# Pooled sums with the probabilities as stationary operand, in a vision-tower kernel on one core

## The chip, the core and the metric

The kernel runs on one core of one Trainium2 chip. The core has five engines that run their own instruction streams: TensorE (PE in the profile, with its weight loads shown apart as PEld), VectorE (DVE), ScalarE (ACT), GpSimd (POOL) and SyncE (SP, here only a queue that starts transfers). They meet through semaphores. The metric is the time of one execution on the device, in microseconds (us); lower is better.

## The reference, cut to what matters

The input holds 16 images of 64 channels by 64 by 64 pixels. A token stage turns each image into 64 tokens, one for every window of 8 by 8 pixels; an attention layer, a memory layer with product-key search, a differential attention layer and a feed-forward layer follow. The change lies in the token stage, which for one window is:

```python
q = window mean                      # 1 x 64
qp, kp, vp = q @ Wq.T + bq, kv @ Wk.T + bk, kv @ Wv.T + bv     # kv: 64 pixels x 64 channels, 8 heads of 8
attn = softmax(qp . kp / sqrt(8))    # 8 heads x 64 pixels
ctx = attn @ vp                      # 64
out = q + ctx @ Wo.T + bo
```

The kernel does not form `vp`. Since each head's probabilities add up to one, it sums the pixels themselves under the probabilities (64 channels for every head, the "pooled sums"), multiplies those sums by `Wv` and takes from each head its own 8 rows.

In the memory layer each token fetches 128 rows of a table of keys and values; the rows' numbers come out of the search. That is 16 x 64 tokens x 128 rows in all.

## The kernel before

**Pairs.** Two images make a pair, which fills the 128 partitions; there are 8 pairs. For each pair there are four parts: `front` (token stage, first attention, and the key scores that the search starts from), `search` (top-k search on VectorE, which ends in 128 row numbers per token), `gather` on GpSimd (128 indirect transfers per pair, 8 chunks of 16, line 462), and `rows` with `back` (the fetched rows are summed on TensorE at line 608, then the remaining layers).

**Order.** Every engine's order is written out by hand. A part is a generator, and `in_turns` takes one turn of each part after another; a `yield` ends a turn. Pair 0 goes first alone: `front(0)`, then `search(0, 0)` for the first half of its rows, then `search(0, 1)`. The first gather starts once the first half's row numbers are there. `front(1)` runs together with `rows(0)`; `search(1)` and `front(2)` follow; then a loop of 5 passes runs `front(i + 2)`, `search(i + 1)`, `back(i - 1)` and `rows(i)` in turns; the last two pairs' `back` parts come after it. The GpSimd stream holds nothing but gathers: before a pair's first chunk it waits for the row numbers (`s_idx`) and copies them (lines 447 and 454), and before each chunk it waits until TensorE has summed the same chunk of the pair before (`s_gu`).

**The lines around the change**, in `front` on TensorE:
- line 503: scores. The queries times keys, 32 columns of them, are stationary, 128 pixels stream past, and the output goes to one quarter (32 partitions) of a PSUM bank; 16 matmuls for each half of the pair.
- line 510: the probabilities `prob_a` (128 rows by 1024) are turned in eight 128 by 128 blocks; ScalarE copies them out as `probT_a` in two halves (line 800 by way of line 778).
- line 520: the pooled sums. The pixels, `xT`, are stationary (128 by 128) and 32 columns of probabilities stream past: 32 matmuls.
- line 806: ScalarE copies the sums out as `y_a`, two halves (again recorded at line 778, named `prob_a`, whose buffer `y_a` shares).
- line 527: the sums times `wvT`, two matmuls of 512 columns (called z below); VectorE takes them at line 1029 and goes on with the token's context.

A float32 matmul shows as two records in the trace, so 32 matmuls of line 520 are 64 records. `FB[0]` to `FB[3]` are the front's PSUM banks. In pair 0 ScalarE also loads a function table between the copies (line 782), since `alone` is set there.

Of the kernel before, what the change touches and what calls it, by code (L numbers as in the profile page):

```python
# [25 lines left out]
P = 128  # L26
# [3 lines left out]
GW = 8  # L30
# [78 lines left out]
def vit_tower_kernel(nc, a, out):  # L109
    pairs = a["xw"].shape[0] // P  # L110
    with ExitStack() as ctx:
        def sb(name, shape, dt=F32):
            return ctx.enter_context(nc.sbuf_tensor(name, shape, dt))

        def sem(name):
            return ctx.enter_context(nc.semaphore(name))
# [5 lines left out]
        def part(name, rows=P):  # L122
            lo, n = at[name]
            return packed[0:rows, lo:lo + n]

        ident, ident2, m8, m16 = part("ident"), part("ident2"), part("m8"), part("m16")
# [4 lines left out]
        wqT, wk_bd, wvT, woT2 = part("wqT"), part("wk_bd"), part("wvT"), part("woT2")  # L131
# [24 lines left out]
        xT = sb("xT", [P, GW, 512])  # L156
# [5 lines left out]
        qk = sb("qk", [P, 1024])  # L162
# [3 lines left out]
        prob_a = sb("prob_a", [P, 1024])  # L166
        probT_a = sb("probT_a", [P, 1024])
        y_a = prob_a
        z_a = q_exp
        ctx_a = sb("ctx_a", [P, N])  # L170
        ctx_bd = sb("ctx_bd", [P, P])
# [98 lines left out]
        FB = [ctx.enter_context(nc.psum_tensor(f"front{n}", [P, 512], F32)) for n in range(4)]  # L270
# [28 lines left out]
        s_ptac = sem("pool_probs_turned_copied")  # L299
        s_ya = sem("pool_sums")  # L300
        s_yac = sem("pool_sums_copied")
        s_za = sem("pool_values")
        s_ctx = sem("pool_context")
        s_tok = sem("tokens")
# [88 lines left out]
        def bc(ap, dims, at):  # L393

            for n, axis in zip(dims, at):
                ap = ap.unsqueeze(axis)
                shape = list(ap.shape)
                shape[axis] = n
                ap = ap.broadcast_to(shape)
            return ap  # L400

        def window_pair(gw, q):

            return xw[:, gw * 512 + q * P:gw * 512 + (q + 1) * P]
# [76 lines left out]
        def _(eng):  # L481
            def front(p):
# [9 lines left out]
                for gw in range(GW):  # L492
                    ins = eng.matmul(FB[2][:, gw:gw + 1], q_exp[:, gw * P:(gw + 1) * P], bk2[:, :], start=True, stop=True)
# [3 lines left out]
                for gw in range(GW):  # L497
# [3 lines left out]
                    for q in range(4):  # L501
                        u = (gw * 4 + q) * 32
                        ins = eng.matmul(o[32 * q:32 * q + 32, :], qk[:, u:u + 32], window_pair(gw, q),
                                         start=False, stop=(gw % 4 == 3))
# [3 lines left out]
                for gw in range(GW):  # L508
                    eng.wait_ge(s_pa, 2 * p + gw // 4 + 1)
                    ins = eng.transpose(FB[gw // 4][:, gw % 4 * P:(gw % 4 + 1) * P], prob_a[:, gw * P:(gw + 1) * P],  # L510
                                        ident[:, :])
# [4 lines left out]
                for gw in range(GW):  # L516
                    eng.wait_ge(s_ptac, 2 * p + gw // 4 + 1)
                    for q in range(4):
                        u = (gw * 4 + q) * 32
                        ins = eng.matmul(FB[2 + u // 512][:, u % 512:u % 512 + 32], xT[:, gw, q * P:(q + 1) * P],  # L520
                                         probT_a[:, u:u + 32], start=True, stop=True)
                    if gw % 4 == 3:
                        ins.then_inc(s_ya, 1)
                yield
                for n in range(2):
                    eng.wait_ge(s_yac, 2 * p + n + 1)
                    eng.matmul(FB[n][:, :], wvT[:, :], y_a[:, n * 512:(n + 1) * 512], start=True, stop=True)\  # L527
                       .then_inc(s_za, 1)
                yield
                eng.wait_ge(s_ctx, p + 1)  # L530
# [35 lines left out]
                for m in range(4):  # L566
                    ins = eng.matmul(FB[0][:, m * P:(m + 1) * P], w_pk[:, m * P:(m + 1) * P], xcT[:, :],
                                     start=True, stop=True)
# [6 lines left out]
                for m in range(4):  # L575
                    ins = eng.matmul(FB[1 - m // 2][:, m % 2 * 256:(m % 2 + 1) * 256], qpkT[:, m * P:(m + 1) * P],
                                     keys_bd[:, m, :], start=True, stop=True)
# [179 lines left out]
            def second():  # L757
                for _ in range(7):
                    yield
                eng.wait_ge(s_cs, 16)  # L760

            in_turns(front(0), second())
            in_turns(search(0, 0))
            in_turns(search(0, 1))
            eng.wait_ge(s_cb, 16)
            in_turns(front(1), rows(0, ROWS_AT_0))
            in_turns(search(1))
            in_turns(front(2))
# [7 lines left out]
        def _(eng):  # L776
            def copy(o, i, s, scale=1.0):
                eng.activation(o, i, ACT.Copy, scale=scale).then_inc(s, 1)  # L778

            def preload(func):  # L780

                eng.activation(table_seed[:, :], eps[:, :], func)

            def front(p, alone=False):
                yield
                for n in range(2):
                    eng.wait_ge(s_qk, 2 * p + n + 1)
                    copy(qk[:, n * 512:(n + 1) * 512], FB[n][:, :], s_qkc)
                yield
                for n in range(2):  # L790
                    eng.wait_ge(s_ma, 2 * p + n + 1)
                    for u in range(4):
                        g = 4 * n + u
                        ins = eng.activation(prob_a[:, g * P:(g + 1) * P], FB[n][:, u * P:(u + 1) * P], ACT.Exp,
                                             bias=less_a[:, g:g + 1], accum_out=sum_a[:, g:g + 1])
                    ins.then_inc(s_ea, 1)
                yield
                for n in range(2):
                    eng.wait_ge(s_pta, 2 * p + n + 1)
                    copy(probT_a[:, n * 512:(n + 1) * 512], FB[n][:, :], s_ptac)  # L800
                if alone:
                    preload(ACT.Sqrt)
                yield
                for n in range(2):
                    eng.wait_ge(s_ya, 2 * p + n + 1)
                    copy(y_a[:, n * 512:(n + 1) * 512], FB[2 + n][:, :], s_yac)
                yield
                yield

                def deviation(k):  # L810
                    eng.wait_ge(s_varf, 4 * p + k)
                    eng.activation(std_f[:, :], mv_f[:, 1:2], ACT.Sqrt, bias=eps[:, :]).then_inc(s_stdf, 1)

                deviation(1)
                yield
                deviation(2)
                if alone:
                    preload(ACT.Exp)
                yield
                eng.wait_ge(s_hht, p + 1)  # L820
                copy(hhT[:, :], FB[3][0:C, 0:P], s_hhtc)
                yield
                yield
                eng.wait_ge(s_m1, p + 1)
                eng.activation(p1[:, :], s1[:, :], ACT.Exp, bias=max1[:, :], accum_out=sum1[:, :]).then_inc(s_e1, 1)
                yield
                eng.wait_ge(s_p1t, p + 1)
                copy(p1T[:, :], FB[2][:, 0:P], s_p1tc)
                yield
                eng.wait_ge(s_o1, p + 1)  # L830
                copy(o1T[:, :], FB[3][0:C, 0:P], s_o1c)
                if alone:
                    preload(ACT.Sqrt)
                yield
                deviation(3)
                yield
                deviation(4)
                if alone:
                    preload(ACT.Exp)
                yield  # L840
                eng.wait_ge(s_xct, p + 1)
                copy(xcT[:, :], FB[1][0:C, 0:P], s_xctc)
                yield
                eng.wait_ge(s_qc, p + 1)
                copy(qpkT[:, :], FB[0][:, :], s_qcc)
                yield
                for n in range(2):
                    eng.wait_ge(s_sim, 2 * p + n + 1)
                    copy(sims[:, n * 512:(n + 1) * 512], FB[1 - n][:, :], s_simc)
# [125 lines left out]
        def _(eng):  # L975
# [10 lines left out]
            def front(p):  # L986
# [6 lines left out]
                for n, loaded in enumerate(s_x):  # L993
                    eng.wait_ge(loaded, 16 * (p + 1))
                    ins = eng.tensor_reduce(qsum[:, n * 32:(n + 1) * 32],  # L995
                                            xw[:, n * 2048:(n + 1) * 2048].rearrange("p (w x) -> p w x", w=32),
                                            AX.X, ALU.add)
                step(ins)
                for b in range(2):
                    r = slice(b * C, b * C + C)  # L1000
# [26 lines left out]
                for n in range(2):  # L1027
                    eng.wait_ge(s_za, 2 * p + n + 1)
                    ins = eng.tensor_tensor(z_a[:, n * 512:(n + 1) * 512].rearrange("p (g r) -> p g r", r=16),  # L1029
                                            FB[n][:, :].rearrange("p (g r) -> p g r", r=16),  # L1030
                                            bc(m8[:, :], [32], [1]), ALU.mult)
                step(ins)
                step(eng.tensor_reduce(ctx_a[:, :], z_a[:, :].rearrange("p (g r) -> p g r", r=16), AX.X, ALU.add))
                for b in range(2):
                    r = slice(b * C, b * C + C)
                    ins = eng.tensor_scalar(ctx_bd[r, r], ctx_a[r, :], bv2[r, 0:1], None, ALU.add)
# [429 lines left out]
```

## Time and profile before

| | us |
|---|---|
| three runs: median (lowest to highest) | 1495.5 (1491.22 to 1496.24) |
| the profiled execution: its own time | 1495.97 |
| its span, first to last instruction | 1494.2 |
| busy in the span: POOL / DVE / PE / PEld / ACT | 1001.9 / 728.5 / 726.9 / 527.2 / 353.0 |
| all 512 matmul records of line 520, busy | 94.8 |
| all 1024 indirect transfers of line 462, issued by POOL, busy | 999.1 |

Busy time of different engines overlaps, so the table does not add up to the span; which engine's work ends the run is read from the waits and from the order of time. One profiled execution is the source of all durations below, and 1.8 us lie around its span (1495.97 against 1494.2).

### The profile page before, as it was taken

The numbers are of one execution on the slowest core, as the hardware profiler recorded it, in microseconds if no ns is written. First come the engines' busy times: TensorE is split into PE (matmuls) and PEld (weight loads), VectorE is DVE, ScalarE is ACT, GpSimd is POOL, SyncE is SP. The second block draws the span as 40 slices with busy tenths as digits, with TensorE's granted clock in tenths as the row PEclk, the third lists the DMA queues.
The fourth block names the chain that finished last, engine by engine and source line by source line (L and its number), as shares of the span: only waits on it lengthen the run. The fifth ranks groups of instructions, "written<-read, shape, count | busy, mean of one in ns | idle before, by whom it ended". The sixth has DMA issues, their size and how long they took to land. (4 is left out here: it accounts for less than half of the span.)

```text
span 1494.2 us, 16407 instructions
## 1 busy us (share of the span) xinstructions
PE 726.9 (49%) x4952; PEld 527.2 (35%) x4952; DVE 728.5 (49%) x2969; ACT 353.0 (24%) x998; POOL 1001.9 (67%) x1037
## 2 busy tenths in 40 slices
PE   4512731866657753576256651675236212622253
PEld 3401520646345542364235431544123102421132
DVE  3276266268569664565357554656236500222015
ACT  2200210223433330234013420343024100400032
POOL 0017777777777777777777777777777777777710
PEclk9555555556665655556556555666555555555555
DMA  5201411231411411141113211111111111111100
GB/s 208 113 6 51 166 52 49 87 129 51 163 51 51 162 51 55 51 161 52 54 50 118 96 52 52 51 49 53 53 52 51 51 54 51 53 53 53 53 9 1
DMA packets 37884, 105.33 MB, mean 70 GB/s; under 512 B 17968, under 2 KB 17968, under 8 KB 34480
## 3 DMA queue, kind: packets, MB, share of 16 engines
q0 software_dynamic: 32768, 67.17, 15.6%
q1 hardware_dynamic: 3456, 33.56, 5.6%
q10 hardware_dynamic: 1584, 3.82, 0.7%
q14 instruction: 57, 0.47, 0.1%
q8 instruction: 19, 0.31, 0.1%
HBM read 104.22 MB, written 0.26 MB: 70 GB/s over the span
## 5 line engine op out<-in xcount | busy, mean ns | idle before, releaser
L462 POOL DMA_INDIRECT gath<-in_table,idx_live x1024 | 999.1, 976 | 317.2 <-issue 307.2
L608 PE MATMUL sums<-gath,w_live 128*32 128x128 f32 x2048 | 129.6, 402 | 404.5 <-DMA gath<-in_table,idx_live 404.5
L608 PEld LDWEIGHTS sums<-gath,w_live 128*32 128x32 f32 x2048 | 73.4, 153 | 451.7 <-DMA gath<-in_table,idx_live 416.2
L1207 DVE TENSOR_REDUCE max<-back 128x4 f32<-128x512 f32 x16 | 10.9, 690 | 209.4 <-PE back L651 209.0
L520 PE MATMUL front<-probT_a,xT 128*128 128x32 f32 x512 | 94.8, 363 | 0.0
L520 PEld LDWEIGHTS front<-probT_a,xT 128*128 128x128 f32 x512 | 94.3, 290 | 0.9 <-issue 0.9
L454 POOL COPY idx_live<-idx_stage 128x64 uint32<-128x64 uint32 x2 | 0.5, 240 | 104.8 <-DVE idx_stage L1134 104.8
L778 ACT ACTIVATE k_exp<-back 64x512 f32<-64x512 f32 x16 | 8.6, 584 | 238.6 <-PE back L639 238.6
L920 ACT ACTIVATE sp<-back,max 128x128 f32<-128x128 f32 x128 | 44.9, 391 | 24.9 <-DVE max L1230 24.8
L660 PE MATMUL back<-packed,sp 128*128 128x128 f32 x64 | 16.3, 430 | 59.6 <-DVE sp L1213 59.6
L995 DVE TENSOR_REDUCE qsum<-xw 128x32 f32<-128x2048 f32 x16 | 35.9, 2280 | 16.9 <-issue 13.8
L591 PE MATMUL front<-packed,fidx 64*64 64x64 f32 x64 | 5.8, 323 | 76.7 <-DVE fexp L1124 76.7
L1029 DVE TENSOR_TENSOR q_exp<-front,packed 128x512 f32<-128x512 f32 x16 | 11.1, 692 | 64.8 <-PE front L527 64.8
L705 PE MATMUL back<-k_exp,q3T 128*128 128x512 f32 x64 | 41.1, 729 | 0.0
L1118 DVE TENSOR_REDUCE fidx<-sims 128x16 f32<-128x800 f32 (+1 forms) x42 | 39.1, 930 | 1.4
L1115 DVE TENSOR_TENSOR sims<-pos,packed 128x800 f32<-128x800 f32 (+1 forms) x42 | 39.0, 929 | 0.9
L1004 DVE TENSOR_SCALAR qp<-front,packed 128x64 f32<-128x64 f32 x8 | 2.3, 284 | 73.7 <-PE front L486 73.7
L1230 DVE TENSOR_REDUCE max<-back 128x4 f32<-128x512 f32 x32 | 22.1, 692 | 32.4 <-PE back L705 32.4
L778 ACT ACTIVATE prob_a<-sums 128x512 f32<-128x512 f32 x16 | 9.5, 591 | 109.7 <-PE sums L608 109.7
L651 PE MATMUL back<-kv,k_exp 64*128 64x128 f32 x128 | 35.0, 428 | 0.0
L778 ACT ACTIVATE sp<-back 128x512 f32<-128x512 f32 x32 | 18.2, 596 | 70.0 <-PE back L660 38.4
L660 PEld LDWEIGHTS back<-packed,sp 128*128 128x128 f32 x64 | 11.7, 218 | 62.9 <-DVE sp L1213 62.3
(277 smaller groups left out, 1816.5 us busy)
## 6 DMA issues: line engine op xcount, KB each, us to landing
xw<-in_xw SPq DMA_DIRECT2D x16, 1024.0 KB, 6.6
xT<-in_xT SPq DMA_DIRECT2D x8, 2048.0 KB, 14.3
gath<-in_table,idx_live POOLq DMA_INDIRECT x1024
packed<-in_packed ACTq DMA_DIRECT2D x1, 1665.5 KB, 19.9
packed<-in_packed ACTq DMA_DIRECT2D x1, 1320.5 KB, 11.5
packed<-in_packed ACTq DMA_DIRECT2D x1, 490.0 KB, 6.3
out_h<-out_sb ACTq DMA_DIRECT2D x8, 32.0 KB
```

The source lines that it names most:

```text
L462: eng.indirect_dma_start(gath[:, t, :], None, a["table"], bass.IndirectOffsetOnAxis(idx_live[:, side, t:t + 1], axis=0))\
L520: ins = eng.matmul(FB[2 + u // 512][:, u % 512:u % 512 + 32], xT[:, gw, q * P:(q + 1) * P], probT_a[:, u:u + 32], start=True, stop=True)
L608: ins = eng.matmul(sums[g:g + 32, c % 4 * P:(c % 4 + 1) * P], w_live[:, lo:lo + 32], gath[:, t, :], start=(t % 4 == 0), stop=(t % 4 == 3))
L651: ins = eng.matmul(BB[1 + n][:, h % 4 * P:(h % 4 + 1) * P], qc[:, h * P:(h + 1) * P], kv[0:C, :, h], start=False, stop=(h % 4 == 3))
L660: ins = eng.transpose(BB[1 + h // 4][:, h % 4 * P:(h % 4 + 1) * P], s2[:, h * P:(h + 1) * P], ident[:, :])
L705: eng.matmul(BB[n % 3][:, :], q3T[:, m * P:(m + 1) * P], k_exp[:, m, half * 4:half * 4 + 4, :], start=False, stop=True).then_inc(s_s3, 1)
L778: eng.activation(o, i, ACT.Copy, scale=scale).then_inc(s, 1)
L920: ins = eng.activation(s3[:, h, :], BB[h // 4 % 3][:, h % 4 * P:(h % 4 + 1) * P], ACT.Exp, bias=max3[:, h:h + 1], accum_out=sum3[:, h:h + 1])
L995: ins = eng.tensor_reduce(qsum[:, n * 32:(n + 1) * 32], xw[:, n * 2048:(n + 1) * 2048].rearrange("p (w x) -> p w x", w=32), AX.X, ALU.add)
L1115: step(eng.tensor_tensor(o, bc(pos[:, h:h + n, j:j + 8], [nc_], [3]), bc(places_of[:, :], [n, 8], [1, 2]), ALU.is_equal))
L1118: step(eng.tensor_reduce(fidx[:, :].rearrange("p (h j) -> p h j", h=NH)[:, h:h + n, j:j + 8], o, AX.X, ALU.add))
L1230: eng.tensor_reduce(max3[:, 4 * n:4 * n + 4], BB[n % 3][:, :].rearrange("p (h x) -> p h x", h=4), AX.X, ALU.max, negate=True).then_inc(s_m ...
```

## The change

The operands of the pooled sums change places. The 32 columns of probabilities become the stationary operand and 128 columns of `xT` stream past; the output, 32 rows by 128, goes to one quarter of the partitions of a PSUM bank, and four matmuls in a row fill the four quarters. The result is the transpose of what it was. It is copied out as `yT_a` (which takes the free buffer `qk`), turned by eight 128 by 128 transposes into `FB[0]` and `FB[1]`, and copied out once more, now as `y_a`. The matmuls by `wvT` write `FB[2]` and `FB[3]` in place of `FB[0]` and `FB[1]`, and VectorE reads them there. Two semaphores are new: `s_yt` (turned) and `s_ytc` (turned and copied).

```diff
+        yT_a = qk
...
-                        ins = eng.matmul(FB[2 + u // 512][:, u % 512:u % 512 + 32], xT[:, gw, q * P:(q + 1) * P],
-                                         probT_a[:, u:u + 32], start=True, stop=True)
+                        ins = eng.matmul(FB[2 + gw // 4][32 * q:32 * q + 32, gw % 4 * P:(gw % 4 + 1) * P],
+                                         probT_a[:, u:u + 32], xT[:, gw, q * P:(q + 1) * P], start=True, stop=True)
                     if gw % 4 == 3:
                         ins.then_inc(s_ya, 1)
                 yield
-                for n in range(2):
-                    eng.wait_ge(s_yac, 2 * p + n + 1)
-                    eng.matmul(FB[n][:, :], wvT[:, :], y_a[:, n * 512:(n + 1) * 512], start=True, stop=True)\
+                for gw in range(GW):
+                    if gw % 4 == 0:
+                        eng.wait_ge(s_yac, 2 * p + gw // 4 + 1)
+                        eng.nop(nofuse=True)
+                    ins = eng.transpose(FB[gw // 4][:, gw % 4 * P:(gw % 4 + 1) * P], yT_a[:, gw * P:(gw + 1) * P],
+                                        ident[:, :])
+                    if gw % 4 == 3:
+                        ins.then_inc(s_yt, 1)
+                for n in range(2):
+                    eng.wait_ge(s_ytc, 2 * p + n + 1)
+                    eng.matmul(FB[2 + n][:, :], wvT[:, :], y_a[:, n * 512:(n + 1) * 512], start=True, stop=True)\
                        .then_inc(s_za, 1)
...
                 for n in range(2):
                     eng.wait_ge(s_ya, 2 * p + n + 1)
-                    copy(y_a[:, n * 512:(n + 1) * 512], FB[2 + n][:, :], s_yac)
-                yield
+                    copy(yT_a[:, n * 512:(n + 1) * 512], FB[2 + n][:, :], s_yac)
+                yield
+                for n in range(2):
+                    eng.wait_ge(s_yt, 2 * p + n + 1)
+                    copy(y_a[:, n * 512:(n + 1) * 512], FB[n][:, :], s_ytc)
                 yield
...
-                                            FB[n][:, :].rearrange("p (g r) -> p g r", r=16),
+                                            FB[2 + n][:, :].rearrange("p (g r) -> p g r", r=16),
```

TensorE in `front(0)`, from the turning of the probabilities to the token's output, before:

```order
L510 MATMUL front<-packed,prob_a 128x128 x8
L520 MATMUL front<-probT_a,xT 128x32 x32
L527 MATMUL front<-prob_a,packed 128x512 x2
L531 MATMUL front<-packed,ctx_bd 128x64
L532 MATMUL front<-packed,q_bd 128x64
```

The same place after (lines stand 3 to 11 further down):

```order
L513 MATMUL front<-packed,prob_a 128x128 x8
L523 MATMUL front<-xT,probT_a 32x128 x32
L532 MATMUL front<-packed,qk 128x128 x8
L538 MATMUL front<-prob_a,packed 128x512 x2
L542 MATMUL front<-packed,ctx_bd 128x64
L543 MATMUL front<-packed,q_bd 128x64
```

The 32 matmuls have the shape of the scores' now, and eight transposes stand between them and z.

ScalarE in `front(0)`, where `prob_a<-front` behind the table load is the copy of the sums, before:

```order
L778 ACTIVATE probT_a<-front 128x512 [waits pool_probs_turned] x2
L782 ACT_TABLE_LOAD
L782 ACTIVATE table_seed<-packed 128x1
L778 ACTIVATE prob_a<-front 128x512 [waits pool_sums] x2
L812 ACTIVATE std_f<-mv_f,packed 128x1 [waits front_variances] x2
```

After, where `qk<-front` is the copy of the sums as they come and `prob_a<-front` that of the turned ones:

```order
L789 ACTIVATE probT_a<-front 128x512 [waits pool_probs_turned] x2
L793 ACT_TABLE_LOAD
L793 ACTIVATE table_seed<-packed 128x1
L789 ACTIVATE qk<-front 128x512 [waits pool_sums] x2
L789 ACTIVATE prob_a<-front 128x512 [waits pool_sums_turned] x2
L826 ACTIVATE std_f<-mv_f,packed 128x1 [waits front_variances] x2
```

Two copies are added, behind the two that were there.

TensorE in a pass of the loop, at the turn of z (`sums<-gath` are the sums of fetched rows, `back<-` the layers of an earlier pair), before:

```order
L608 MATMUL sums<-gath,w_live 32x128 [waits rows_fetched0_0]
L608 MATMUL sums<-gath,w_live 32x128 x7
L527 MATMUL front<-prob_a,packed 128x512 [waits pool_sums_copied] x2
L684 MATMUL back<-packed,xn_b 64x128 [waits back_input]
L608 MATMUL sums<-gath,w_live 32x128 [waits rows_fetched0_1]
```

After:

```order
L619 MATMUL sums<-gath,w_live 32x128 [waits rows_fetched0_0]
L619 MATMUL sums<-gath,w_live 32x128 x7
L532 MATMUL front<-packed,qk 128x128 [waits pool_sums_copied]
L532 MATMUL front<-packed,qk 128x128 x3
L532 MATMUL front<-packed,qk 128x128 [waits pool_sums_copied]
L532 MATMUL front<-packed,qk 128x128 x3
L538 MATMUL front<-prob_a,packed 128x512 [waits pool_sums_turned_copied] x2
L695 MATMUL back<-packed,xn_b 64x128 [waits back_input]
L619 MATMUL sums<-gath,w_live 32x128 [waits rows_fetched0_1]
```

TensorE now waits twice within this turn, for ScalarE's copy before the transposes and for its copy after them; on ScalarE a table load and the square root of `back` (`std_b`) lie between those two copies.

## Rows read from the trace of the kernel before

**Rows 1.** Waits of POOL: line, releaser, us in total, times, longest.
```profile
POOL gath L462 <- issue: 307.2, 1008, 0.3
POOL idx_live L454 <- DVE idx_stage L1134: 104.8, 1, 104.8
...
POOL gath L462 <- DMA gath<-in_table,idx_live: 2.1, 7, 0.3
```

**Rows 2.** Line 462 by itself: ns min/median/max, first and last start; the page's group.
```profile
L462 POOL DMA_INDIRECT gath<-in_table,idx_live x1024: 940/944/1872, 106.5 to 1423.3; - x171
...
L462 POOL DMA_INDIRECT gath<-in_table,idx_live x1024 | 999.1, 976 | 317.2 <-issue 307.2
```

**Rows 3.** Timeline where the gathers begin and end: start, us, instruction, [idle before].
```profile
104.93 0.23 DVE L1134 CAST idx_stage<-front 128x64 uint32<-128x64 f32 x1 [0.88 <-PE front L591]
...
105.30 0.23 POOL L454 COPY idx_live<-idx_stage 128x64 uint32<-128x64 uint32 x1 [104.84 <-DVE idx_stage L1134]
...
1425.86 1.08 PE L608 MATMUL sums<-gath,w_live 128*32 128x128 f32 x16 [8.95 <-DMA gath<-in_table,idx_live]
```

**Rows 4.** Timeline of `front(0)` from the turned probabilities to z.
```profile
31.67 0.66 PE L510 MATMUL front<-packed,prob_a 128*128 128x128 f32 x4 [2.01 <-DVE prob_a L1023]
...
33.34 1.12 PE L510 MATMUL front<-packed,prob_a 128*128 128x128 f32 x4 [1.00 <-DVE prob_a L1023]
...
34.25 13.70 PE L520 MATMUL front<-probT_a,xT 128*128 128x32 f32 x64
34.49 0.60 ACT L778 ACTIVATE probT_a<-front 128x512 f32<-128x512 f32 x1 [1.52 <-PE front L510]
35.10 1.28 ACT L782 ACT_TABLE_LOAD   x1
36.40 0.20 ACT L782 ACTIVATE table_seed<-packed 128x1 f32<-128x1 f32 x1
...
47.76 3.76 PE L527 MATMUL front<-prob_a,packed 128*128 128x512 f32 x4
...
51.56 0.69 DVE L1029 TENSOR_TENSOR q_exp<-front,packed 128x512 f32<-128x512 f32 x1 [0.95 <-PE front L527]
```

**Rows 5.** Timeline, TensorE: the scores, line 503, in `front(0)` and in the loop.
```profile
24.80 0.59 PE L500 MATMUL front<-mask_rb,mask_lb 128*128 128x512 bf16 x1
25.32 1.94 PE L503 MATMUL front<-xw,qk 128*32 128x128 f32 x32
...
470.24 1.08 PE L503 MATMUL front<-xw,qk 128*32 128x128 f32 x32
```

**Rows 6.** Stretches: us, busy (x instructions) of each engine, granted clock (PEclk), DMA share, GB/s.
```profile
33.60:48.00 14.40, 14.40 (x69) 14.40 (x69) 0.00 (x0) 2.69 (x5) 0.00 (x0) 0.50 0.00 0
468.00:470.00 2.00, 2.00 (x33) 1.39 (x33) 1.79 (x8) 1.85 (x5) 1.39 (x3) 0.50 0.13 35
470.50:472.00 1.50, 0.82 (x32) 0.56 (x22) 1.43 (x5) 1.50 (x11) 0.98 (x2) 1.00 0.16 44
```

**Rows 7.** Timeline, TensorE: 512-column matmuls at two rates; eight 128-column records not in quarters.
```profile
1453.81 1.91 PE L705 MATMUL back<-k_exp,q3T 128*128 128x512 f32 x2
...
1457.34 1.02 PE L705 MATMUL back<-k_exp,q3T 128*128 128x512 f32 x2
...
72.78 2.07 PE L567 MATMUL front<-xcT,packed 64*128 64x128 f32 x8 [0.57 <-ACT xcT L778]
```

**Rows 8.** Pair 1's row numbers written and taken; PE's waits for landings.
```profile
L1134 DVE CAST idx_stage<-front x1: 291/291/291, 255.4 to 255.4; 128x128 uint32<-128x128 f32 x1
...
L447 POOL COPY idx_live<-idx_stage x1: 294/294/294, 271.7 to 271.7; 128x128 uint32<-128x128 uint32 x1
...
PE sums L608 <- DMA gath<-in_table,idx_live: 404.5, 56, 10.7
```

**Rows 9.** Timeline of a loop pass around z, PE.
```profile
484.69 8.50 PE L520 MATMUL front<-probT_a,xT 128*128 128x32 f32 x64
...
495.89 2.73 PE L527 MATMUL front<-prob_a,packed 128*128 128x512 f32 x4
```

More of the change, by code:

```diff
@@ L301, in vit_tower_kernel @@
         s_yac = sem("pool_sums_copied")
+        s_yt = sem("pool_sums_turned")
+        s_ytc = sem("pool_sums_turned_copied")
         s_za = sem("pool_values")
```

## The prediction

> **What bounds the kernel now.** I read the waits of the engines first, then the line that works most, then the order of time at its two ends. POOL, which issues the gathers, waits once for anything that can move: 104.8 us at the start, for the row numbers that VectorE writes; what else stands ahead of its transfers is 0.3 us of issue between two of them, 307.2 us in all [rows 1]. Line 462 issues 1024 transfers, 0.944 us in the median, the first at 106.5 us and the last at 1423.3 us [rows 2]. So the span is three stretches in a row: about 105 us before the first gather, 1318 us of gathers without a pause that waits for another engine, and some 70 us from the last gather to the end (1494.2, the span). TensorE, where the change lies, waits 404.5 us for rows to land, in 56 waits [rows 8]: beside the gathers it has time to spare, and work saved there makes those waits longer. It is different in the first stretch: `front(0)` runs alone, one engine handing on to the next, up to the row numbers at 104.93 us and POOL's copy at 105.30 us [rows 3]. What `front(0)` saves between its inputs and the row numbers, the first gather gains, and all that follows moves with it. So the question is what the change does to the one `front(0)`.
>
> **What it removes there.** In `front(0)` line 520 holds TensorE for 13.70 us, 64 records from 34.25 us, 0.214 us apart; z follows at 47.76 us and takes 3.76 us, so it ends at 51.52 us, and VectorE's second half starts at 51.56 us [rows 4]. The row of this stretch has the clock at 0.50, 1.2 GHz, the lower of its two levels [rows 6].
>
> **What takes its place.** (1) The 32 matmuls in quarters. The scores, line 503, have the same shape (32 columns stationary, 128 streaming, the four quarters in turn): one half, 32 records, takes 1.94 us in `front(0)` and 1.08 us in a loop pass [rows 5]. The loop's two stretches show what lies between: up to 470 us the clock is 0.50, from 470.5 us it is 1.00 [rows 6]. Two halves at the lower level are 3.9 us, 34.25 to 38.1 us. They need no more than before: the turned probabilities of the second half are copied by 34.49 + 0.60 = 35.1 us [rows 4].
>
> (2) The first added wait: the copy of `yT_a`, 0.60 us a half. ScalarE is free of its table load and the seed at 36.60 us [rows 4]; the first half's sums are there at 36.2 us, so that copy runs 36.6 to 37.2 us, under the second half's matmuls, and costs nothing. The second half's runs 38.15 to 38.75 us and is in the open. Behind TensorE's wait stands all of the front, but nothing else in pair 0.
>
> (3) Eight transposes. Line 510 is the same work: four take 0.66 us at 31.67 us and 1.12 us at 33.34 us [rows 4]; I read these as the two levels of the clock. The first four run under the copy of the second half.
>
> (4) The second added wait: the copy of `y_a`, 0.60 us; the first half's runs under the second four transposes, and z can start once these are done.
>
> (5) z itself is unchanged apart from its banks: 3.76 us at the lower level. At the upper one a 512-column matmul takes 1.02 us instead of 1.91 us [rows 7], so two take about 2.0 us.
>
> Sum with everything at the lower level: sums to 38.1, transposes to 39.2 and 40.35, z from 40.4 to 44.2 us, against 51.52 us: **7.3 us earlier**. Sum with the clock up from the second half of the sums on: 36.2 + 1.1 = 37.3 us, copied by 37.9, second four transposes done at 38.6, z from 38.65 to 40.65 us: **10.9 us earlier**. Which of the two? In the loop the clock rose while line 503 ran [rows 5, 6], and in `front(0)` the first transposes after that line went at the fast rate, the next four at the slow one [rows 4], so the gain came late and was short. I take the sums at the lower level and what follows at the upper: sums to 38.1, copy to 38.75, transposes to 39.45, z from 39.5 to 41.5 us, **10.0 us earlier**; it lies between the two ends, nearer the fast one, as these two rows are the nearest kin.
>
> A rule of the Trainium skill speaks against the new shape. First the row: line 500 is a full-width matmul, 24.80 to 25.39 us, and line 503 in quarters starts at 25.32 us, before that ends [rows 5]; I see no gap and charge none. The skill, "TensorEngine Tiling (Array Packing)", Key Properties, says that changing the tiling mode, not just the tile, drains TensorE. The change adds two such switches to each front, and the trace shows no price for them.
>
> **The other fronts and the loop.** Seven more fronts save TensorE time and gain nothing, as they lie beside gathers. In a loop pass line 520 took 8.50 us and z came at 495.89 us [rows 9]. There TensorE's new wait for the second copy also waits for what stands ahead of that copy on ScalarE, the square root of `back`; behind it are queued z, `back`'s transpose and the sums of the next half chunk, and POOL waits for those sums only when it comes to the same chunk of the next pair, a whole pair's gathers later. The cover is the 404.5 us of waits for landings; were it gone, two or three us in each of the five passes would show. The load of pair 1's pixels starts some 10 us earlier, since it waits for the sums; nothing in `front(0)` after them touches those buffers. Pair 1's row numbers are written at 255.4 us and taken at 271.7 us [rows 8]; they follow landings, so they move along.
>
> Made against the profiled execution: 1495.97 - 10.0 = **1486.0 us**. The median of the runs is 0.5 us lower than that execution, far below their spread of 5.0 us, so I give the same number for it.
>
> **The rivals.**
> - *The clock stays low.* Line 520's whole 13.70 us ran at 0.50 [rows 4, 6]. For: that row. Against: line 503 in the loop. Then 7.3 us: 1488.7 us.
> - *The copies set the pace.* If both copies of a pair stand in the open, each behind all the matmuls ahead of it, z starts at 38.1 + 1.2 + 2.25 + 1.2 = 42.75 us and ends at 46.5 us: 5.0 us earlier, 1491.0 us. For: two hand-overs are new. Against: a copy takes 0.60 us and a half of the matmuls 1.94 us, and the halves alternate. The skill names this case on the same page, PSUM Bottleneck: after a fourfold gain on TensorE the copying out of PSUM may become the bottleneck.
> - *The quarters do not overlap* (the change doesn't do what it says, and the side of slower). Eight 128-column records that are not in quarters take 2.07 us, 0.259 us each [rows 7]; 64 are 16.6 us, the sums end at 50.85 us, z 6.05 us later at 56.9 us: 5.4 us later, 1501.4 us. It turns to a loss once the sums take more than 45.45 - 34.25 = 11.2 us, 0.175 us a record. Against: line 503 packs such a record into 0.061 us, with another stationary operand but the same shape.
> - *The gain is hidden.* Something after `front(0)` waits for what does not move, as a transfer. For: nothing that I find; the waits of `front(0)` after z are hand-overs between engines. Then 1496.0 us.
>
> **How the numbers follow.** Forecast 0.70, low clock 0.16, copies 0.05, hidden 0.05, no overlap 0.04. One cost is unknown in all of them: the gathers' issue. Its busy time is 999.1 us, and 1024 at the median of 0.944 us would be 966.7 us; the 32.4 us over it come from single slow issues of up to 1.872 us [rows 2], and which ones are slow may change with what runs beside them; a tenth of it, 3.2 us, either way is my estimate. The range goes from 10.9 + 3.2 us of gain to 7.3 - 3.2 us: 1481.9 to 1491.9 us, rounded to 1481.5 and 1492. The cases inside hold 0.90 or so, less a little at the edges. About 0.3%, 4.5 us, is what a measurement of this kernel can tell from no change. Faster by more: the forecast, most of the low clock, half of the copies, 0.85 together; within 0.3%: 0.11; slower: 0.04, the quarters that do not overlap.
>
> **What would show it.** In the profile after: line 523 in `front(0)` about 3.9 us in 64 records, or less; two copies and eight transposes between 36 and 40 us; z's end at 41 to 42 us, not 51.5; the first gather's copy near 95 us in place of 105.30; gathers still without waits, so POOL's one wait falls from 104.8 to about 95 us; TensorE's waits for landings up. Wrong would be: the sums over 11 us, z at 44 us or later (low clock, or copies), a new wait of POOL on `s_gu` or `s_idx`, or a first gather that is early and an end that is not.

## The result, and the profile after

| | us |
|---|---|
| changed kernel, four runs: median (lowest to highest) | 1478.09 (1478.06 to 1481.46) |
| before, four runs: median (lowest to highest) | 1495.3 (1491.22 to 1496.24) |
| ratio, 95% interval | 0.9904 (0.9888 to 0.9919) |
| the profiled execution after: its own time, its span | 1478.11, 1476.3 |

The median is 17.2 us lower where 10.0 us were forecast, and lies below the range of 1481.5 to 1492 us. Two later comparisons, each beside new runs of the kernel before, gave 0.9929 (0.9914 to 0.9944) and 0.9921 (0.9905 to 0.9936). In those two the medians of the changed kernel, 1482.94 and 1482.44 us, lie inside the range, 10.2 and 10.6 us below the runs beside them. So the first comparison was a favourable draw, and what it drew is the subject of the experiments.

The waits of POOL after (line, releaser, us in total, times, longest), against [rows 1]:

```profile
POOL gath L465 <- issue: 307.1, 1007, 0.3
POOL idx_live L457 <- DVE idx_stage L1148: 90.1, 1, 90.1
```

And the gathers' line by itself (ns min/median/max, first and last start) with the page's group, against [rows 2]:

```profile
L465 POOL DMA_INDIRECT gath<-in_table,idx_live x1024: 941/947/1881, 91.7 to 1405.5; - x171
...
L465 POOL DMA_INDIRECT gath<-in_table,idx_live x1024 | 995.9, 973 | 317.4 <-issue 307.1
```

The structure is the one that was read before: one wait at the start, then gathers without a break. The first wait is 14.7 us shorter, not 10. From the first to the last gather it is 1313.8 us, where it was 1316.8 us.

The timeline of TensorE, ScalarE and VectorE in `front(0)`, where the scores are line 506 now, the sums line 523, the transposes line 532 and z line 538, against [rows 4 and 5]:

```profile
23.81 1.08 PE L506 MATMUL front<-xw,qk 128*32 128x128 f32 x32
...
30.04 1.12 PE L513 MATMUL front<-packed,prob_a 128*128 128x128 f32 x4 [0.42 <-DVE prob_a L1037]
31.08 2.49 PE L523 MATMUL front<-xT,probT_a 128*32 128x128 f32 x64
31.19 0.60 ACT L789 ACTIVATE probT_a<-front 128x512 f32<-128x512 f32 x1 [0.94 <-PE front L513]
31.80 1.28 ACT L793 ACT_TABLE_LOAD   x1
...
33.21 1.07 ACT L789 ACTIVATE qk<-front 128x512 f32<-128x512 f32 x2
33.93 1.12 PE L532 MATMUL front<-packed,qk 128*128 128x128 f32 x8 [0.36 <-ACT qk L789]
34.60 1.09 ACT L789 ACTIVATE prob_a<-front 128x512 f32<-128x512 f32 x2 [0.32 <-PE front L532]
35.25 1.98 PE L538 MATMUL front<-prob_a,packed 128*128 128x512 f32 x4 [0.20 <-ACT prob_a L789]
36.48 1.48 DVE L1043 TENSOR_TENSOR q_exp<-front,packed 128x512 f32<-128x512 f32 x2 [6.30 <-PE front L538]
```

Two things are to be seen. The sums take 2.49 us, and from their start to z's end it is 37.23 - 31.08 = 6.15 us; before it was 51.52 - 34.25 = 17.27 us. That is 11.1 us by the change. But the sums start 3.2 us earlier too, and what stands ahead of them is untouched: the scores went at 1.08 us a half in this execution and at 1.94 us in the one before.

The stretches of the same place (us, busy of PE, PEld, DVE, ACT, POOL, granted clock, DMA share, GB/s) of the changed kernel, against [rows 6]:

```profile
30.00:34.00 4.00, 3.61 (x69) 2.96 (x70) 0.18 (x1) 3.03 (x6) 0.00 (x0) 0.72 0.00 0
34.00:38.00 4.00, 3.03 (x12) 1.42 (x12) 1.39 (x3) 1.36 (x3) 0.00 (x0) 1.00 0.80 258
```

In the first stretch the clock is 0.72 on average: it rose while the sums ran. Over the transposes and z it is at its upper level (2.4 GHz). At the end of the run the tail is the same: the last sums of fetched rows, against [rows 3], and 68.3 us behind their start to the span's end, as before.

```profile
1408.03 1.08 PE L619 MATMUL sums<-gath,w_live 128*32 128x128 f32 x16 [8.97 <-DMA gath<-in_table,idx_live]
```

So the 17.9 us between the two profiled executions' spans are 3.2 ahead of the sums, 11.1 in the changed block, 0.5 from z to POOL's first copy, 3.0 to 3.1 in the gathers, and 0.1 in the tail.

### The profile page after: what moved, and what is told of

Its sections match the earlier page's. It is cut to its first block, busy times and chain, and to the rows that moved or that the text cites. A ratio compares the mean times of both kernels' runs of the same rounds, so it can differ in the third digit from the quotient of the medians.

```text
span 1476.3 us, 16567 instructions
## 1 busy us (share of the span) xinstructions
PE 645.3 (44%) x5016; PEld 441.9 (30%) x5016; DVE 729.7 (49%) x2969; ACT 361.3 (24%) x1014; POOL 998.7 (68%) x1037
## 4 chain that ended last, share of the span: by engine, by line
POOL 34%; issue 11%; PE 2%; DVE 1%; ACT 1%; DMA 1%; POOLq 0%; DVEq 0%
POOL gath L465 34%; DMA gath<-in_table,idx_live 1%; ACT sp L934 0%; PE back L662 0%; PE back L727 0%; ACT sp L900 0%; PE back L721 0%; ACT k_exp L927 0%; PE back L682 0%; DVE g L1304 0%; DVE g L1272 0%; PE back L716 0%; POOL idx_live L450 0%; ACT v L789 0%; PE back L750 0%
## 5 line engine op out<-in xcount | busy, mean ns | idle before, releaser
L619 PE MATMUL sums<-gath,w_live 128*32 128x128 f32 x2048 | 127.6, 396 | 447.4 <-DMA gath<-in_table,idx_live 447.4
L457 POOL COPY idx_live<-idx_stage 128x64 uint32<-128x64 uint32 x2 | 0.5, 241 | 90.1 <-DVE idx_stage L1148 90.1
L1009 DVE TENSOR_REDUCE qsum<-xw 128x32 f32<-128x2048 f32 x16 | 35.9, 2280 | 16.7 <-issue 13.6
L789 ACT ACTIVATE qk<-front 128x512 f32<-128x512 f32 x32 | 19.0, 597 | 86.2 <-PE front L493 78.1
L538 PE MATMUL front<-prob_a,packed 128*128 128x512 f32 x32 | 24.7, 916 | 29.0 <-ACT prob_a L789 29.0
L1043 DVE TENSOR_TENSOR q_exp<-front,packed 128x512 f32<-128x512 f32 x16 | 11.1, 691 | 40.8 <-PE front L538 40.7
```

Of the source, the lines that this page charges most:

```text
L538: eng.matmul(FB[2 + n][:, :], wvT[:, :], y_a[:, n * 512:(n + 1) * 512], start=True, stop=True)\
L619: ins = eng.matmul(sums[g:g + 32, c % 4 * P:(c % 4 + 1) * P], w_live[:, lo:lo + 32], gath[:, t, :], start=(t % 4 == 0), stop=(t % 4 == 3))
L1009: ins = eng.tensor_reduce(qsum[:, n * 32:(n + 1) * 32], xw[:, n * 2048:(n + 1) * 2048].rearrange("p (w x) -> p w x", w=32), AX.X, ALU.add)
```

## The experiments

Theory A: the change is worth the block, 10 to 11 us; the 3.2 us ahead of it and the 3 us in the gathers are the chance of one execution. Theory B: all 17 us belong to the change.

**Both kernels again, unchanged.** No edit.

> The kernel before, unchanged, for a second profile. Two theories of the 17.9 us between the first two profiles (14.8 us by the first gather's copy, 3.1 us in the gathers): theory A says 11.1 us are the change itself (line 520's start to the end of the product by wvT), and that the 3.2 us ahead of it and the 3.1 us in the gathers are the chance of one execution (when the clock rose, which issues were slow). Theory B says that all of it belongs to the change. A expects this run's first copy anywhere from 101 to 106 us, line 520 to start anywhere from 31 to 34.3 us, and L462 busy from 995 to 1002 us. B expects 105, 34.25 and 999 us again. Time by both 1491 to 1496 us.

> The changed kernel, unchanged, for a second profile and a narrower ratio. A expects the first copy between 90 and 94.5 us with line 523 starting between 31 and 34.5 us, line 523 to the end of z 6 to 8 us, L465 busy 994 to 1002 us, time 1478 to 1483 us. B expects 90.5, 31.1 and 996 us again and 1478 us.

The kernel before had a median of 1491.5 us in ten runs (ratio to its other runs 0.9997, 0.9981 to 1.0012), the changed one 1482.94 us in six (0.9929). The profile of the kernel before, scores, sums and z, then POOL's wait:

```profile
23.51 1.08 PE L503 MATMUL front<-xw,qk 128*32 128x128 f32 x32
...
30.65 13.70 PE L520 MATMUL front<-probT_a,xT 128*128 128x32 f32 x64
44.16 3.76 PE L527 MATMUL front<-prob_a,packed 128*128 128x512 f32 x4
```

```profile
POOL idx_live L454 <- DVE idx_stage L1134: 100.8, 1, 100.8
```

The changed kernel's, with the stretch (as in [rows 6]) that holds most of its sums:

```profile
23.52 1.08 PE L506 MATMUL front<-xw,qk 128*32 128x128 f32 x32
...
30.78 3.64 PE L523 MATMUL front<-xT,probT_a 128*32 128x128 f32 x64
34.35 1.51 PE L532 MATMUL front<-packed,qk 128*128 128x128 f32 x8
36.05 1.99 PE L538 MATMUL front<-prob_a,packed 128*128 128x512 f32 x4 [0.19 <-ACT prob_a L789]
```

```profile
30.00:34.00 4.00, 4.00 (x67) 3.41 (x67) 0.00 (x0) 2.67 (x5) 0.00 (x0) 0.50 0.00 0
```

This time the kernel before had the fast scores, and its sums started at 30.65 us, 3.6 us earlier than in its first profile, with not one instruction altered. The clock records of the two traces differ there: the first rise to the upper level stands at 29.8 us in the first profile, behind the scores, and at 21.3 us in this one, ahead of them. Its block is 17.27 us again, the changed kernel's 7.26 us: 10.0 us. Here the clock rose only behind the new sums, at 35.1 us, so old and new sums are compared at one level: 13.70 and 3.64 us. B is refuted: the stretch ahead of the change swings by itself.

**The new form in pair 0 alone, and in the other pairs alone.**

```diff
-                        ins = eng.matmul(FB[2 + gw // 4][32 * q:32 * q + 32, gw % 4 * P:(gw % 4 + 1) * P],
-                                         probT_a[:, u:u + 32], xT[:, gw, q * P:(q + 1) * P], start=True, stop=True)
+                        if isinstance(p, int) and p == 0:
+                            ins = eng.matmul(FB[2 + gw // 4][32 * q:32 * q + 32, gw % 4 * P:(gw % 4 + 1) * P],
+                                             probT_a[:, u:u + 32], xT[:, gw, q * P:(q + 1) * P], start=True, stop=True)
+                        else:
+                            ins = eng.matmul(FB[2 + u // 512][:, u % 512:u % 512 + 32], xT[:, gw, q * P:(q + 1) * P],
+                                             probT_a[:, u:u + 32], start=True, stop=True)
...
```

The transposes, copies and banks follow the same condition; in the second kernel the condition is reversed.

> The new form for pair 0 alone; pairs 1 to 7 as before. A (all of the gain lies ahead of the first gather): as the changed kernel, 1478 to 1483 us, first copy 90 to 94.5 us, gathers as before within their scatter. B (the seven other fronts gave the 3.1 us in the gathers): 1481 us or more, L462 busy 999 us.

> Pair 0 as before, the new form for pairs 1 to 7. A: no gain, 1491 to 1496 us, first copy 101 to 106 us, though TensorE is some 60 us less busy and waits that much longer for landings. B: 3 us faster than before, 1488 to 1493 us, with L462 busy 996 us.

Pair 0 alone: 1482.04 us, ratio 0.9926 (0.9911 to 0.9942), the whole gain. The other seven: 1494.58 us, ratio 1.0005 (0.9992 to 1.0018), none. In pair 0 alone the scores were slow (1.94 us), the sums started at 34.28 us, and the block was 6.44 us; POOL's one wait was 93.4 us. So with slow scores the new form gives 93.4 us where the old one gives 104.8, with fast ones 90.1 or 90.9 where the old gives 100.8.

**TensorE kept at work ahead of `front(0)`,** in both kernels, to take the swing away: `keep_busy(32)` is 32 times four matmuls of zeros in quarters, into `BB[0]`, which nothing reads before it is written again.

```diff
+            eng.wait_ge(s_zero, 1)
+            keep_busy(32)
             eng.wait_ge(s_cf, 16)
-            eng.wait_ge(s_zero, 1)
             eng.wait_ge(s_mask, 1)
```

> The kernel before, with 128 matmuls of zeros (the form of the scores, in quarters, to a bank of the back that is free) put on TensorE at the start, from the zeros' semaphore at about 3.3 us, while it has nothing to do until 15.7 us. Theory A: what stands ahead of line 520 in front(0) swings by 3 to 4 us between executions with the moment when the clock first rises; a TensorE that has worked ahead of 15.7 us starts at the upper level every time. A expects the scores at 1.08 us a half in every profile, line 520 to start at 27 to 31 us, and 1486 to 1491.5 us, with a spread of runs under 4 us; line 520 itself still 8 to 13.7 us. Rival (the swing is something else, such as the arrival of the pixels): nothing changes, 1490 to 1497 us, line 520 from 31 to 34 us.

> The changed kernel with the same 128 matmuls of zeros at the start. A: line 523 starts at 27 to 31 us as line 520 does in the kernel before with the same matmuls, 1475 to 1480 us, and the difference between the two, taken with the clock alike, is 9 to 11.5 us, not 17. Rival B (the change is worth 17 us): the difference stays at 15 us or more.

This did not fix what it should. The kernel before came to 1492.7 us (0.9999, 0.9987 to 1.0011), the changed one to 1482.74 us (0.9923, 0.9906 to 0.9939). Theory A had expected 1486 to 1491.5 and 1475 to 1480 us, and the first median lies where the rival had it (1490 to 1497 us). Two reasons are in the changed kernel's profile:

```profile
12.60 1.14 PE L765 MATMUL back<-w_live 128*32 128x128 f32 x33 [1.09 <-issue]
17.01 0.41 PE L489 MATMUL front<-qT,packed 128*128 128x64 f32 x2 [3.27 <-DVE qT L1022]
19.05 3.78 PE L493 MATMUL front<-q_exp,packed 128*128 128x512 f32 x4 [1.64 <-DVE q_exp L1026]
...
26.42 1.94 PE L506 MATMUL front<-xw,qk 128*32 128x128 f32 x32
```

And the stretch of the scores, first in the changed kernel, then in the kernel before, each with the added matmuls:

```profile
24.00:30.00 6.00, 6.00 (x68) 4.57 (x72) 1.01 (x3) 0.40 (x3) 0.00 (x0) 0.50 0.00 0
```

```profile
24.00:30.00 6.00, 3.59 (x76) 2.66 (x75) 2.88 (x8) 2.54 (x15) 0.00 (x0) 1.00 0.01 3
```

The first product starts at 17.01 us, where it was 15.73 us without the added matmuls: VectorE's second half of the pixels landed that much later. And the upper clock was gone again by the 512-column products (3.78 us, the slow rate, in both kernels). In the kernel before it was back ahead of the scores, which took 1.08 us at a clock of 1.00; here it was not, and they took 1.94 us at 0.50. So the attempt failed, but these two stretches show that the swing goes with the clock. The difference of the two medians is 10.0 us, against B; the swing itself stayed.

**The quarters' order.** Four matmuls in a row to one quarter instead of one to each.

```diff
-                for gw in range(GW):
-                    eng.wait_ge(s_ptac, 2 * p + gw // 4 + 1)
-                    for q in range(4):
+                for n in range(2):
+                    eng.wait_ge(s_ptac, 2 * p + n + 1)
+                    for q in range(4):
+                        for gw in range(4 * n, 4 * n + 4):
...
```

> The changed kernel with the 16 matmuls of each half in another order: four in a row to the same quarter, then the next quarter (inner loop over the blocks instead of the quarters). Same instructions, same operands. If the quarters' overlap is what makes the sums short, the 64 records take 6.8 to 16.6 us in place of 2.5 to 3.6 us in front(0), and the time is 4 to 13 us above the changed kernel, 1483 to 1495 us. If the form of the operands alone does it (32 columns to load instead of 128), the sums stay under 4.5 us and the time at 1478 to 1484 us.

```profile
34.37 5.28 PE L524 MATMUL front<-xT,probT_a 128*32 128x128 f32 x64
```

Neither expectation holds: 5.28 us is between them. But the clock rose at 36.5 us, while these matmuls ran, and the 13.70 us were all at 0.50. Compared at 0.50, a record starts every 0.214 us with the old operands, every 0.107 us here and every 0.053 us with the quarters in turn (the second profile of the changed kernel). So the new operands halve the time, and the order halves it again; by an estimate from these spacings, the 64 records one quarter at a time would take 6.8 us at 0.50, against 3.64 us in turn. The time, 1483.43 us (0.993, 0.991 to 0.9951), can't be told from that of the changed kernel.

**An attempt at a faster version.** The changed kernel with the matmuls of zeros at the start and 92 more of them in idle stretches of `front(0)`.

```diff
+                if isinstance(p, int) and p == 0:
+                    keep_busy(4)
...
```

> The changed kernel with the 128 matmuls of zeros at the start and 92 more in five idle stretches of TensorE in front(0): 16 behind the scores, 16 behind z, 24 behind the token, 12 behind the attention scores, 24 behind the projection. An attempt at a version faster than both. A: what remains of front(0)'s TensorE work goes at the upper level more often, 2 to 5 us less ahead of the first gather than in the changed kernel: first copy at 83 to 88 us, 1472 to 1478 us. Against it: where the clock is down, the added matmuls take twice as long and may run into the work behind them, 1480 us or more.

1482.53 us, 0.9922 (0.9906 to 0.9938): the same as the changed kernel. The expectation failed: POOL's wait was 90.0 us, not 83 to 88. The start lost 1.2 us to the later pixels, and TensorE's pieces between the token and the scores of the attention were faster by fractions of a us each.

**A third profile of both.** No edit.

> The changed kernel once more, for the ratio beside runs of the kernel before on the same chip, and for a third profile. Theory A (block 10 to 11 us, the rest chance of single executions): ratio 0.991 to 0.9935, and its own runs in two groups some 4 us apart as those of the kernel before are. Theory B (17 us): ratio 0.9895 or less.

> The kernel before, a third profile: A expects line 520 at 13.7 us and z's end 17.3 us after its start, wherever it starts (30.5 to 34.3 us), and the total to follow the first gather's start.

The changed kernel: 1482.44 us in six runs, 0.9921 (0.9905 to 0.9936), as theory A expected; its two groups of runs some 4 us apart do not show clearly (1478.69, 1480.26, and four from 1482.23 to 1482.92 us). As for the kernel before, the single run that was profiled took 1498.89 us. Its block is 17.28 us, from 34.41 us; the changed kernel's 6.70 us, from 34.47 us, both with slow scores:

```profile
34.41 13.70 PE L520 MATMUL front<-probT_a,xT 128*128 128x32 f32 x64
47.93 3.76 PE L527 MATMUL front<-prob_a,packed 128*128 128x512 f32 x4
```

```profile
34.47 3.44 PE L523 MATMUL front<-xT,probT_a 128*32 128x128 f32 x64
...
39.20 1.97 PE L538 MATMUL front<-prob_a,packed 128*128 128x512 f32 x4
```

**The old sums twice, in pair 0 alone.**

```diff
+                        for _ in range(2 if isinstance(p, int) and p == 0 else 1):
...
```

> The kernel before with each matmul of line 520 issued twice in front(0) alone (the same result; 64 matmuls instead of 32). A: what stands between the inputs and the first gather counts one to one, so 8.5 to 13.7 us more: 1502 to 1508 us, first gather 10 to 14 us later. If the gathers could take up part of it, less than 8 us.

1506.41 us, ratio 1.0085 (1.0066 to 1.0104): 13.4 us more than the median of the kernel before beside it, 1493.02 us. The profile shows the 27.35 us of the doubled line, 13.65 us more, and POOL's wait at 118.4 us, 13.4 to 13.6 us above the two profiles with slow scores:

```profile
34.22 27.35 PE L521 MATMUL front<-probT_a,xT 128*128 128x32 f32 x128
```

```profile
POOL idx_live L454 <- DVE idx_stage L1135: 118.4, 1, 118.4
```

So added time ahead of the first gather counts nearly one to one.

**The new sums without the turning, in pair 0.** The matmuls change as in the first diff above, nothing else does; the transposes and the second copies are left out, so pair 0's values are other ones.

> The kernel before with the new matmuls in front(0) alone and nothing turned: the transposes and the second copies are left out, and z takes the sums of pair 0 as they lie, so pair 0's values are other ones. It prices what the change adds. A: line 520's start to z's end 4.5 to 6 us instead of 6.2 to 7.3 us with the turning, so 1 to 2 us below the changed kernel: 1476 to 1482 us, ratio 0.989 to 0.993. If the two hand-overs between TensorE and ScalarE cost more than their busy time shows, 3 us or more below it.

```profile
30.74 3.64 PE L521 MATMUL front<-xT,probT_a 128*32 128x128 f32 x64
34.31 2.25 PE L531 MATMUL front<-prob_a,packed 128*128 128x512 f32 x4
```

The block is 36.56 - 30.74 = 5.82 us, beside 7.26 us in the execution of the changed kernel with the same scores and the same 3.64 us: the eight transposes, the two copies and their hand-overs cost 1.4 us on the path. They put z's start 1.7 us later, and z then ran 0.3 us faster, as the clock rose ahead of it and not within it. The 10.0 us between the blocks of the two second profiles are made up so, with this execution between them: 9.9 us from the sums, 1.8 us from z at the upper level, less 1.7 us for what was added. POOL's wait is 89.4 us, the shortest of all. The time, 1482.31 us (0.9927, 0.9911 to 0.9943), does not show it; its gathers took 1316.5 us from first to last.

**Eight profiles side by side** (us; the block is from the sums' start to z's end):

| kernel | form in pair 0 | scores, a half | sums start | block | POOL's wait | first to last gather | its time |
|---|---|---|---|---|---|---|---|
| before | old | 1.94 | 34.25 | 17.27 | 104.8 | 1316.8 | 1495.97 |
| before, second | old | 1.08 | 30.65 | 17.27 | 100.8 | 1314.3 | 1490.6 |
| before, third | old | 1.94 | 34.41 | 17.28 | 105.0 | 1318.3 | 1498.89 |
| other pairs alone | old | 1.94 | 34.03 | 16.87 | 103.7 | 1314.4 | 1494.36 |
| changed | new | 1.08 | 31.08 | 6.15 | 90.1 | 1313.8 | 1478.11 |
| changed, second | new | 1.08 | 30.78 | 7.26 | 90.9 | 1313.6 | 1479.31 |
| changed, third | new | 1.94 | 34.47 | 6.70 | 94.0 | 1313.1 | 1482.84 |
| pair 0 alone | new | 1.94 | 34.28 | 6.44 | 93.4 | 1314.9 | 1482.63 |

Each time is POOL's wait plus the gathers plus 74 to 77 us. The runs of both kernels spread accordingly: before 1490.0 to 1499.0 us in 65 runs, after 1478.1 to 1484.0 us in 16, with medians of 1493.1 and 1481.8 us, 11.3 us apart.

## Why the prediction was wrong, point by point

- **What bounds the kernel** was read rightly. Doubling the old sums in pair 0 moved the end by 13.4 us for 13.65 us, the new form in the seven other pairs moved nothing, and POOL still has no wait that another engine sets but the first.
- **The block** was sized at 7.25 us (34.25 to 41.5 us) and took 6.15 to 7.26 us in the four profiles of the table, so the gain is 10.0 to 11.1 us, not 10.0. Of its terms the sums were too dear: "Two halves at the lower level are 3.9 us" was 3.64 us in the second profile, at the lower level throughout, and 2.49 us in the first, where the clock rose while they ran. In the first profile the transposes (1.12 us for eight in a row) and z (1.98 us) went at the upper rate, as forecast (in the second the transposes took 1.51 us, with the clock rising on the way), and the added copies stood in the open only for the 0.36 and 0.20 us that TensorE waited for them.
- **The step that failed** is "Made against the profiled execution": the working took the 34.25 us ahead of the sums as fixed. In the profiles without added matmuls they are 30.7 to 31.1 us where the scores go at 1.08 us a half, and 34.0 to 34.5 us where they go at 1.94 us, in either kernel. The profile of before was of the late kind; the profiled run after was of the early kind, and three of the four runs after lie within 0.05 us of one another, which suggests the same of the other two. That the two profiles drew opposite starts was chance. With 3.2 us from that, 1.1 us from the block, 0.5 us from z to the first copy and 3.1 us from the gathers on top of the 10.0 us, the difference became 17.9 us. With the start alike, in the third profile of the changed kernel, z ends at 41.17 us and POOL's wait is 94.0 us, close to the forecast's 41 to 42 and 95 us; the time, 1482.84 us, lies inside the range. The trace of before had a hint: its scores ran at about half the rate of those in the loop [rows 5], and the range should have held the 3 us that a faster start would give. The bound of 3.2 us for the gathers was nearly reached in the same direction, but the low end of the range had no room for both.
- **The median** of 1495.5 us rested on three runs, of which two were near the upper end; with 65 runs it is 1493.1 us. From there all runs together show a gain of 11.3 us, the two later comparisons alone 10.2 and 10.6 us.
- **The rivals.** The clock staying low is refuted by the rate of z (1.97 to 1.99 us in the four profiles with the new form in the table), though in the second profile the clock rose only behind the sums. The quarters that do not overlap are refuted, and their price was too high: even one quarter at a time, with the clock rising on the way, the records take 5.28 / 64 = 0.083 us, not 0.259. The copies as the pace are refuted: copies and transposes together cost 1.4 us of path. The Trainium skill's warning ("TensorEngine Tiling (Array Packing)", PSUM Bottleneck) points to the right place, as TensorE's only waits in the block are for copies out of PSUM, but here they are short. For the switch into the quarters the prediction charged nothing, and that was a little too low: in the two second profiles the last four turned blocks start at 29.74 us alike, and the sums 0.91 us later with the old operands and 1.04 us later with the new ones, 0.13 us more. The Trainium skill ("TensorEngine Tiling (Array Packing)", Key Properties) says that changing the tiling mode drains TensorE. The 0.13 us agrees with that; that a drain takes it is not shown.
- **The loop.** The new wait was priced at two or three us a pass if it were not covered. TensorE waited for the second copy 29.0 us in six waits, up to 6.0 us each:

```profile
PE sums L619 <- DMA gath<-in_table,idx_live: 447.4, 62, 10.5
...
PE front L538 <- ACT prob_a L789: 29.0, 6, 6.0
```

  The gathers show none of it: the waits for landings rose from 404.5 us [rows 8] to 447.4 us.
- **Open.** From the first to the last gather the profiles scatter between 1312.5 and 1318.3 us. The seven kernels with the old form in pairs 1 to 7 lie at 1314.3 to 1318.3, the seven with the new one at 1312.5 to 1316.5 us; a us or two may belong to the change, but the kernel with the new form there alone showed no gain, and the runs were not enough to tell. What decides in an execution whether the clock rises ahead of the scores or behind them was not found; the one attempt to hold it failed.

## What to carry to other kernels

Where one engine works without a break, look for the stretch ahead of its first instruction: here a us there was nearly a us at the end, and what was saved beside it showed in no median. With 32 moving columns against a stationary operand of 128 by 128, try the operands in each other's places, with the four quarters filled in turn: at the lower clock the sums fell from 13.70 to 3.64 us. Turning the result afterwards cost an eighth of the gain here (1.4 of 17.27 - 5.82 us). Before a sum is made against one profile, look whether the same work goes at another rate elsewhere in the trace, and put that swing into the range.

## What the runs showed of the hardware

The same instructions ahead of the change took 3 to 4 us more or less from one execution to the next, with the moment at which TensorE's clock first rose (21.3 us in the clock records of the second profile of the kernel before, 29.8 and 29.7 us in those of its first and third): scores at 1.08 us a half and sums from 30.65 us in one profile of the kernel before, 1.94 us and 34.25 or 34.41 us in two others. Before its first recorded change the page prints a clock of 1.00 while matmuls go at the lower rate: in the third profile of the kernel before this stretch holds the slow scores.

```profile
24.00:30.00 6.00, 5.82 (x72) 3.95 (x71) 1.11 (x4) 1.30 (x8) 0.00 (x0) 1.00 0.01 3
```

The old sums ran 13.70 us without a pause at the lower level, and 27.35 us when doubled; the new ones took 3.64 us in turn at the lower level and 2.49 us where the clock rose on the way, and z behind them ran at the upper rate in all four profiles of the table. And 128 matmuls that had no part in the result, put where TensorE was idle, went with a later landing of the pixels in all three profiles that have them: TensorE's first product started at 16.92 to 17.14 us, where it was 15.50 to 15.86 us without them. The cause of that is not shown.
